# Attention units in pairs: one stretch of row tiles, one of full and one of column tiles for two units

## What was changed

Two units form a window, so a sequence has three. In a window TensorE does all scores of the next pair (row tiles), then their masks, the turnings, the ring's work and the projection (full tiles), then the values of both units of this pair (column tiles). ScalarE copies the turned tile of the first unit of a pair and VectorE that of the second. The outputs of a pair lie in `ps_o` and, for some units, in a bank of `ps_t`; they are copied one window later. The projection of the last sequence goes to the second half of `ring`, and its copies to one of two buffers `ob`. The exponents have two buffers `pb` instead of three. The helpers of the tail take the slot of `ob`.

```diff
@@ buffers, helpers
-        ob = sb("ob", W)
+        ob = [sb(f"ob{i}", W) for i in range(2)]
-            pb = [sb(f"pb{i}", 1024, F32, ph) for i in range(3)]
+            pb = [sb(f"pb{i}", 1024, F32, ph) for i in range(2)]
+            def bank_out(u):
+
+                if u in FIRST:
+                    return ps_o[:] if u == 2 else ps_t[:, 0:512]
+                return ps_t[:, 0:256] if u == 3 else ps_o[:, 256:512] if u == 1 else ps_o[:, 0:256]
+            def pair(b, w):
+
+                return [(b + w // WINDOWS, w % WINDOWS * 2 + i) for i in range(2)]
...
@@ GpSimd
                     def attend(b, slot):
...
+                        for w in range(WINDOWS):
+                            if exists(b, w + 1):
+                                for nb, nu in pair(b, w + 1):
+                                    weigh(nb, nu)
...
@@ VectorE
                     def attend(b, slot):
...
+                        for w in range(WINDOWS):
+                            following = pair(b, w + 1) if exists(b, w + 1) else []
+                            for nb, nu in following:
+                                largest(nb, nu)
+                            copy_turned(b, 2 * w + 1)
+                            if w == 0 and within(b, 2):
                                 feed_first(b + 2, slot)
...
+                            if w == 1 and later(b, 1):
+                                tail_first(dve, b - 1, 1 - slot)
+                            for nb, nu in following[0:1]:
+                                invert(nb, nu)
+                            if w == 0 and later(b, 2):
+                                tail_third(dve, b - 2, slot)
+                            if w == 1 and within(b, 2):
                                 feed_second(b + 2, slot)
...
+                            if w == 2 and later(b, 1):
+                                tail_second(dve, b - 1, 1 - slot)
+                            for nb, nu in following[1:2]:
+                                invert(nb, nu)
@@ ScalarE
                     def exponent(b, u):
...
-                        if later(b, 1) or u >= 3:
-                            act.wait_ge(q["t_made"], b * UNITS + (u - 2))
+                        if later(b, 1) or u >= 2:
+                            act.wait_ge(q["t_made"], b * UNITS + (u - 1))
...
+                    def take_projection(b, slot, h):
                         act.wait_ge(q["proj_made"], b * 2 + (2 - h))
...
+                        c = W if h == 1 else D
+                        act.activation(ob[slot][:, h * D:(h + 1) * D], ring[:, c:c + D], ACT.Copy).then_inc(q["proj_read"], 1)
+
+                    def window(b, slot, w):
+                        other, prep = 1 - slot, within(b, 1)
+                        if w > 0:
+                            take_out(b, w - 1)
+                        elif later(b, 1):
+                            take_out(b - 1, 2)
+                        if w == 0 and later(b, 1):
+                            take_queries(b, slot, 3)
+                        if w == 1 and prep:
+                            take_keys(b + 1, other)
...
+                        if w == 2 and prep:
+                            take_queries(b + 1, other, 1)
+                        copy_turned(b, 2 * w)
+                        if prep:
+                            if w == 0:
+                                take_z(b + 1, other)
+                            elif w == 1:
+                                take_queries(b + 1, other, 0)
                             else:
...
+                                take_queries(b + 1, other, 2)
...
+                        if exists(b, w + 1):
+                            for nb, nu in pair(b, w + 1):
+                                exponent(nb, nu)
@@ TensorE
                     def turn(b, u):
 
                         pe.wait_ge(q["norm_ready"], b * UNITS + (u + 1))
...
+                        if u % 2 == 1:
+                            pe.wait_ge(q["t_act"], b * WINDOWS + (u + 1) // 2)
+                        elif later(b, 1) or u >= 2:
+                            pe.wait_ge(q["t_dve"], b * WINDOWS + u // 2)
+                            pe.wait_ge(q["o_read"], b * UNITS + u)
...
+                    def project(b, h):
+
+                        pe.wait_ge(q["o_read"], b * UNITS + UNITS)
+                        o = ring[:, W:W + D] if h == 1 else ring[:, D:W]
...
+                    def window(b, slot, w):
+                        other, prep = 1 - slot, within(b, 1)
+                        following = pair(b, w + 1) if exists(b, w + 1) else []
+                        for nb, nu in following:
+                            scores(nb, slot if w + 1 < WINDOWS else other, nu)
+                        for nb, nu in following:
+                            mask(nu)
+                        turn(b, 2 * w)
+                        if w == 0:
+                            if later(b, 1):
+                                ring_free(b + 1, 0)
+                                project(b - 1, 1)
+                            if prep:
                                 turn_z(b + 1, other)
...
+                        elif prep:
+                            queries(b + 1, 2 * w - 2)
+                        turn(b, 2 * w + 1)
+                        if w == 0:
+                            if later(b, 1):
+                                if prep:
+                                    ring_free(b + 1, 1)
+                                else:
+                                    pe.wait_ge(q["proj_read"], b * 2 - 1)
+                                project(b - 1, 0)
+                            if prep:
+                                keys(b + 1)
+                        elif prep:
+                            queries(b + 1, 2 * w - 1)
+                        values(b, slot, 2 * w)
+                        values(b, slot, 2 * w + 1)
```

More of the change, by code:

```diff
@@ L574, in scale, with tail_first, tail_second @@
             dve.wait_ge(q[own], at + HALVES)
-        def tail_first(dve, b):
+        def tail_first(dve, b, slot):
             dve.wait_ge(q["proj_read"], b * 2 + 2)
-            halves_stats(dve, [ob[:, 0:D], ob[:, D:W]], raw_t, mv_o, "tail_own", b * TAIL)
+            halves_stats(dve, [ob[slot][:, 0:D], ob[slot][:, D:W]], raw_t, mv_o, "tail_own", b * TAIL)
             dve.tensor_scalar(ve_o[:], var(mv_o), EPS, None, ALU.add).then_inc(q["var_o"], 1)
-        def tail_second(dve, b):
+        def tail_second(dve, b, slot):
             dve.wait_ge(q["pow_o"], b + 1)
-            scale(dve, ob, mv_o, rs_o, "tail_own", b * TAIL + 4)
-            v = ob[:].rearrange("p (h d) -> p h d", h=HALVES)
+            scale(dve, ob[slot], mv_o, rs_o, "tail_own", b * TAIL + 4)
+            v = ob[slot][:].rearrange("p (h d) -> p h d", h=HALVES)
             dve.tensor_tensor(v, v, lnog[:].unsqueeze(1).to_broadcast((P, HALVES, D)), ALU.mult).then_inc(q["tail_own"], 1)
@@ L605, in program @@
             FIRST = (2, 5)
-            T_DVE = (1, 3)
+            WINDOWS = 3
             BLOCKS = 6
@@ L688, in within, with exists, at_out @@
                 return not isinstance(b, int) or b + k < B
[L690 to L711, removed]
+            def exists(b, w):
+                return not isinstance(b, int) or 0 <= b * WINDOWS + w < B * WINDOWS
+            def bank_out(u):
+                if u in FIRST:
+                    return ps_o[:] if u == 2 else ps_t[:, 0:512]
+                return ps_t[:, 0:256] if u == 3 else ps_o[:, 256:512] if u == 1 else ps_o[:, 0:256]
+            def at_out(u):
+                return FIRST.index(u) * 512 if u in FIRST else 1024 + (0, 1, None, 2, 3)[u] * 256
+            def pair(b, w):
+                return [(b + w // WINDOWS, w % WINDOWS * 2 + i) for i in range(2)]
             def heads_of(u):
@@ L788, in attend @@
                     def attend(b, slot):
[L789 to L804, removed]
+                        for w in range(WINDOWS):
[3 more added lines that the diff above has]
+                            if w == 0 and within(b, 2):
+                                power(rs_y, ve_y, "var_y", b + 2, "pow_y")
+                            if w == 0 and within(b, 3):
+                                gather(b + 3, 1 - slot)
+                            if w == 1 and within(b, 2):
+                                power(rs_x[slot], ve_x, "var_x", b + 2, "pow_x")
+                            if w == 1 and later(b, 1):
+                                power(rs_o, ve_o, "var_o", b - 1, "pow_o")
+                            if w == 2 and later(b, 1):
+                                power(rs_o, ve_o, "var_p", b - 1, "pow_p")
                     for w in range(WAVES):
@@ L822, in _ @@
                         pool.wait_ge(q[f"y_out{i}"], stored_of(i, NS))
+                    weigh(0, 0)
+                    weigh(0, 1)
                     sequences(attend)(pool)
@@ L974, in copy_turned @@
                         dve.wait_ge(q["t_made"], b * UNITS + (u + 1))
```

(141 more changed lines are left out.)

26 lines of the change are left out of this document (7 added, 19 removed).

## The computation

```python
xn = layernorm(layernorm(x), ln_g, ln_b)
q = (xn @ w_q.T)            # 16 heads of 64
k, v = split(xn @ w_kv.T)   # one head of 64 for all
sim = q @ k.T, masked above the diagonal, scaled
out = softmax(sim) @ v
out = layernorm(out @ w_out.T, lno_g, lno_b)
x = x + out
```

## The kernel as it stood

| | before |
|---|---|
| median of 3 runs (lowest to highest) | 1040.65 us (1040.57 to 1042.1) |
| the profiled execution: its time, its span | 1040.5 us, 1038.7 us |
| PE busy, share of the span | 907.8 us, 87% |
| DVE busy | 613.5 us, 59% |
| ACT busy | 536.0 us, 52% |
| POOL busy | 372.6 us, 36% |
| granted TensorE clock, mean | 0.942 |

### One profiled run, no edit

The page is one execution under the profiler, slowest core; times in us unless marked ns, Lnnn a source line. Parts: engine busy times, 40 slices in busy tenths (PEclk is TensorE's granted clock), DMA queues, the critical chain, the costliest instruction groups (busy, mean ns, idle before and its releaser), DMA issues. The chain is left out here.

```text
span 1038.7 us, 19778 instructions
## 1 busy us (share of the span) xinstructions
PE 907.8 (87%) x5848; PEld 703.8 (68%) x5848; DVE 613.5 (59%) x1827; ACT 536.0 (52%) x1682; POOL 372.6 (36%) x710
## 2 busy tenths in 40 slices
PE   3683507989999999999999999999869999999996
PEld 1353407879767777667767766777647888888885
DVE  6797684335456556666655667664547646446543
ACT  2435103333587777777776778777642333332422
POOL 4105156021266656655665665654440000000000
PEclk9895557998999999999999999999979999999999
DMA  9100016565500000000000000000000000000000
GB/s 313 59 1 0 0 39 201 167 180 158 171 9 6 7 6 7 5 0 5 5 5 5 5 5 0 6 2 1 1 1 1 1 11 11 11 10 10 1 11 20
DMA packets 39713, 37.80 MB, mean 36 GB/s; under 512 B 4992, under 2 KB 31456, under 8 KB 39264
## 3 DMA queue, kind: packets, MB, share of 16 engines
q1 hardware_dynamic: 37600, 32.81, 10.5%
q0 software_dynamic: 2048, 4.20, 1.3%
HBM read 26.77 MB, written 10.22 MB: 36 GB/s over the span
## 5 line engine op out<-in xcount | busy, mean ns | idle before, releaser
L785 POOL TENSOR_SCALAR pb<-pb,rec 128x128 f32<-128x128 f32 (+1 forms) x512 | 212.8, 434 | 116.2 <-DVE rec L970 115.4
L1045 ACT ACTIVATE pb<-ps_s,neg 128x128 f32<-128x128 f32 (+1 forms) x512 | 207.8, 430 | 46.5 <-DVE neg L961 46.5
L961 DVE TENSOR_REDUCE neg<-ps_s 128x4 f32<-128x1024 f32 (+1 forms) x96 | 116.6, 1214 | 86.5 <-PE ps_s L1195 48.2
L1045 ACT ACTIVATION_READ_ACCUMULATOR pb<-ps_s,neg 128x1 f32 x512 | 110.6, 216 | 0.0
L1187 PE MATMUL ps_s<-kt,qt 64*128 64x128 f32 (+1 forms) x1024 | 109.8, 343 | 0.9 <-DVE res L934 0.8
L1212 PE MATMUL ps_t<-ident,pb 128*128 128x128 f32 x768 | 100.4, 274 | 2.3 <-POOL pb L785 1.6
L1187 PEld LDWEIGHTS ps_s<-kt,qt 64*128 64x128 f32 x1024 | 75.1, 186 | 34.2 <-issue 25.6
L1212 PEld LDWEIGHTS ps_t<-ident,pb 128*128 128x128 f32 x768 | 87.9, 141 | 8.8 <-POOL pb L785 3.1
L1377 POOL TENSOR_TENSOR rs_out<-ve_out,neg_half 128x4 f32<-128x4 f32 x8 | 8.1, 1007 | 224.9 <-DVE ve_out L1446 224.9
L1054 ACT ACTIVATE pt<-ps_t 128x1024 f32<-128x1024 f32 x64 | 65.6, 1026 | 43.0 <-PE ps_t L1212 42.9
L1169 PE MATMUL ring<-xf,wq 128*128 128x256 f32 x256 | 68.9, 392 | 8.6 <-ACT vv L1030 6.9
(11 more groups left out here) (266 smaller groups left out, 1934.4 us busy)
## 6 DMA issues: line engine op xcount, KB each, us to landing
w1b<-in SPq DMA_DIRECT2D x46, 256.0 KB, 3.0
sorted_x<-zero SPq DMA_DIRECT2D x1, 2944.0 KB, 12.6
xin<-sorted_x SPq DMA_DIRECT2D x46, 64.0 KB
sorted_y<-res SPq DMA_DIRECT2D x46, 64.0 KB, 2.9
xs<-in SPq DMA_DIRECT2D x4, 512.0 KB, 6.1
w<-in SPq DMA_DIRECT2D x1, 2048.0 KB, 18.2
w<-in SPq DMA_DIRECT2D x2, 1024.0 KB, 8.2
out<-xs SPq DMA_DIRECT2D x8, 256.0 KB, 2.3
```

The source lines that it names most:

```text
L785: last = pool.tensor_scalar(v, v, rec[u % 2][:, j:j + 1], 1.0, ALU.mult, ALU.mult)
L961: dve.reduce_max(neg[u % 2][:, 0:heads], banks_of(u).rearrange("p (e k) -> p e k", e=heads), AX.X, negate=True).then_inc(q["max_ready"], 1)
L1045: last = act.activation(pb[u % 3][:, c], s[:, c], ACT.Exp, bias=neg[u % 2][:, j:j + 1], accum_out=tot[u % 2][:, j:j + 1])
```

## A guess before measuring

TensorE was taken as the limit before, and a more serial line from exponents to next scores after: 28.9 us a sequence, 1.4 less, 22 us over sixteen, some given back by filling and draining; 1019 us, range 1000 to 1036.

## Timing with the edit

Run time went down by 0.51%.

The kernel after takes 1036.06 us (median of 5 runs, 1035.97 to 1037.41), the one before 1042.1 us beside it: a ratio of 0.9949, 95% interval 0.9935 to 0.9964. It is faster by 5 to 6 us (4 to 7 by the interval), half a per cent; 1019 us had been predicted.

What follows compares the result with a forecast made beforehand.

Steps and rivals of the forecast that it cites:

- the sum of a window: Attention, after the last exponent: scores and masks 1.7 us, turning 1.1, copies 1.03 and 0.64, exponents 1.8 and 2.8.
- TensorE is the limit before: Attention of the kernel before: TensorE busy nine tenths or more of nearly every slice, about 30.3 us a sequence.
- twelve switches at 0.35 us, 4.2 us: TensorE in attention: the change saves about twelve tile-shape switches a sequence, each delaying a weight load, some 4.2 us.
- by TensorE alone a sequence would need 26 us: Attention after the change: 26 us a sequence if only TensorE counted; not all expected, as work becomes more serial.
- from the last exponent on, two windows take 8.3 to 9.2 us, the first about 11, 28.9 us in all: Attention after the change: serial windows make a sequence 28.9 us, 1.4 less than before, 22 us over sixteen.
- Two waits it named: Attention: next scores wait for the last exponent (shared four banks); ScalarE takes exponents only behind a turned tile's eviction.
- The way to the other side: Attention: exponent-to-turning chain makes TensorE wait 1 us more each window; 31.9 us a sequence, kernel 1064 us; slower 0.12.

## Review

### Why the prediction was wrong

The prediction's direction was right and its size was not: 22 us were forecast, 5 to 6 us came. The step that failed is the sum of a window, from the last exponent of one pair to the last of the next: it left out the wait for the queries' copy in one window and the scores of a second unit in another, about 1 us each.

- **The main cause.** Putting units in pairs took 3.16 us a sequence of switch gaps from TensorE (idle "issue" before its weight loads, 49.2 us in eight sequences before, 23.9 us after) and gave back 2.96 us as waits of TensorE for other engines (8.2 us before, 31.9 us after). A sequence went from 30.57 to 30.28 us. In the old order TensorE asked for the copy of a turned tile (to multiply it, or to turn the next unit into the same banks) and for new queries only in a window after the one in which they were copied, with other work of its own in between; in the new one it asks for the turned tiles and for the second queries in the very window in which they are copied. Both sums are idle time read from the traces; no run has the switches saved and none of the waits.
- **The waits by name**, a sequence, after: 1.85 us for the copy of the next sequence's queries, 1.30 us for the copy of the first turned tile before the second may be turned into the same banks (twice 0.65 us), 0.33 us for the normalised input, 0.33 us for VectorE's turned tile (which cost nothing, by the 1.87 us that a pair's values take with and without it), 0.19 us for the exponents (gaps as long as that of a switch, so perhaps no wait). That the largest is on the path is shown for 0.75 of its 1.85 us: with the queries' copy moved ahead of two output copies on ScalarE, and nothing else, the wait fell by 0.75 us a sequence and the kernel took 1026.78 us, 9 to 10 us less. For the second the run is mixed: with half of that copy left out its two waits fell by 0.43 us each, but the wait for the queries grew by 0.34 us, the clock fell in some sequences, and the time didn't move (1037.81 us).
- **Step: "TensorE is the limit before".** Nearly. With each unit's exponents cut to one instruction of 1.1 us the kernel before took 1020.17 us; its sequence fell by 1.09 of 30.57 us, and its waits for the keys' and queries' copies behind the exponents on ScalarE (1.03 us) were gone. The kernel after gained as much a sequence with that cut (1.06 us; 1020.63 us), so long exponents are no special cost of the pairs.
- **Step: "twelve switches at 0.35 us, 4.2 us".** The count was right and the price was not: 3.16 us, 0.26 us each. The gaps are not alike: 0.33 to 0.39 us behind 256-column matmuls, 0.81 us behind the 512-column values, 0.17 us from the 128-column turning to the values, and 0.12 us before the masks of the eight-head units (1.9 us in 16), whose scores are 128 columns wide. The Trainium skill says in TensorEngine Tiling (Array Packing), Key Properties, that changing the tiling mode drains TensorE; the trace agrees for these gaps, where loads of one shape that wait for nothing follow each other within 0.08 us, but behind the 64-column matmuls of the keys' block a change of shape shows no more than that (0.07 us).
- **Step: "by TensorE alone a sequence would need 26 us".** Near, but by luck. Without its waits the sequence of the kernel after would be 30.28 - 3.99 = 26.3 us, an estimate from the idle times that was not run. The switches gave 1.0 us less than forecast, and 1.03 us of the old sequence, counted as TensorE's own work, were waits; the two errors cancel.
- **Step: "from the last exponent on, two windows take 8.3 to 9.2 us, the first about 11, 28.9 us in all".** This is the step that failed. Its own terms (1.7 us for scores and masks, 1.1 for the turning, 1.03 and 0.64 for two copies, 3.6 or 4.6 for the exponents) add up to 8.1 and 9.1 us, and with 11 us to about 28.1 and not 28.9 us. Two waits it named, scores behind the last exponent and exponents behind a turned copy, were right, but the windows measure 9.2 us (the third, against 8.1), 10.1 us (the second, against 9.1) and 11.0 us (the first), 30.3 us in all. In the third the sum left out the queries' copy, which the second unit's scores need and ScalarE takes behind the exponents and two output copies: these scores start 1.29 us behind the last exponent. In the second it counted one unit's scores behind the last exponent; TensorE, late from the projections of the first window, starts both there (0.13 us behind the exponents' end), and scores and masks take 2.7 us to the turning and not 1.7 us. The first, which the forecast put at about 11 us with the projections and without a sum, held.
- **The way to the other side: 1 us more of waiting in each window for the chain of exponent, sum, scaling by GpSimd and turning, with two tiles instead of three.** It did not come (and its 31.9 us a sequence would be about 1066 us, not 1064, by the 30.3 us that it counts from): none of TensorE's waits named here is for GpSimd, whose scaling of an eight-head unit ended at 572.21 us, 1.3 us before that unit was turned, and the exponents themselves stood idle for nothing but the largest of each row (6.0 us in the whole kernel). It lay close behind, as the last point tells.
- **Copies out of PSUM.** The Trainium skill, TensorEngine Tiling (Array Packing), PSUM Bottleneck, says that tiling speeds up TensorE but not the copies out of PSUM, which may become the limit, there after a fourfold speedup. Here both kernels have the same tiles and only the order differs; the trace agrees in that TensorE's waits, nearly all for copies out of PSUM, rose from 1.03 to 3.99 us a sequence.
- **What stays open.** With short exponents, the queries first and half of the turned copy together, the kernel took 1009.41 us, 28.72 us a sequence, with a new wait of 1.2 us for GpSimd's scaling. What is left without that wait was not run, nor the kernel with the turned copy's wait alone removed at the full clock.

### What to carry to other kernels

When stretches of an in-order engine are merged to save switches of the tile shape, count for each buffer what stood between its producer and its consumer before, and what stands there after: a gap of 0.3 us saved is lost again to a copy of 0.6 to 1.0 us that used to be hidden. Sum the window from what each first instruction of a stretch needs, all its semaphores, in the order in which the other engine comes to them. After such a change, look for one small copy behind long work on the other engine: here moving one gave more (9 to 10 us) than the merge had (5 to 6 us).

### What the hardware showed

The granted clock fell in the run with half of the turned copy behind a wait of 2.19 us (1.79 us without a matmul): a stretch of 5 us there shows a mean of 0.67, so TensorE was for a part of it at the lower of its two levels, 1.2 GHz, and the sequence took 31.50 instead of 29.87 us. Four of thirteen sequences of that run show it (0.95 in the mean), though five at the full clock have the same wait, so the wait alone does not settle it; in the kernel after, with 1.85 us (1.45 us without a matmul), eight sequences in a row stay at 1.00.
